# Attention scores in products of 32 rows, two heads each

**Profiler page.** The page is one execution under the profiler, slowest core; times in us unless marked ns, Lnnn a source line. Parts: engine busy times, 40 slices in busy tenths (PEclk is TensorE's granted clock), DMA queues, the critical chain, the costliest instruction groups (busy, mean ns, idle before and its releaser), DMA issues.

```text
span 601.5 us, 11196 instructions
## 1 busy us (share of the span) xinstructions
PE 508.0 (84%) x3136; PEld 298.3 (50%) x3137; DVE 346.4 (58%) x941; ACT 238.9 (40%) x515; POOL 314.3 (52%) x517
## 2 busy tenths in 40 slices
PE   6599979989974169999999991867799999889996
PEld 5384434469754123443444440433344898745654
DVE  0136767977797833333334322688799576564543
ACT  0003445744553024334433430323576446754431
POOL 0016976866494033344334421457675575568885
PEclk9799988999995569999999997899799699989999
DMA  4369800000011211111111101240000000000000
GB/s 163 110 230 420 349 1 2 0 1 1 1 45 40 71 27 38 44 35 44 44 35 44 41 22 58 70 149 8 1 2 1 1 0 1 2 1 24 15 23 21
DMA packets 15190, 32.80 MB, mean 55 GB/s; under 512 B 4056, under 2 KB 9159, under 8 KB 14006
## 3 DMA queue, kind: packets, MB, share of 16 engines
q1 hardware_dynamic: 13046, 26.62, 12.6%
q0 software_dynamic: 2112, 5.79, 3.2%
HBM read 27.05 MB, written 5.36 MB: 54 GB/s over the span
## 4 chain that ended last, share of the span: by engine, by line
PE 65%; DVE 11%; POOL 8%; issue 7%; DMA 3%; SPq 3%; ACT 2%; DVEq 1%; POOLq 0%; ACTq 0%
PE psum L1535 19%; PE psum L1564 10%; PE psum L610 8%; PE psum L752 5%; PE psum L315 4%; PE psum L733 3%; PE psum L1544 3%; PE psum L480 3%; SPq L258 2%; DMA scr<-expert_outputs 2%; PE psum L835 2%; POOL rstd L410 2%; PE psum L1525 2%; PE psum L591 2%; PE psum L603 1%
## 5 line engine op out<-in xcount | busy, mean ns | idle before, releaser
L1535 PE MATMUL psum<-w_gu,work 128*64 (+1 forms) x264 | 130.4, 619 | 3.3 <-ACT work L1346 1.4
L1535 PE MATMUL psum<-scr,work 128*64 128x512 f32 x176 | 86.8, 618 | 0.0
L1310 POOL DMA_INDIRECT expert_outputs<-work,dst_u x22 | 34.7, 1575 | 71.9 <-DVE work L1418 71.9
L1535 PEld LDWEIGHTS psum<-w_gu,work 128*64 128x64 f32 (+1 forms) x264 | 37.8, 155 | 53.7 <-issue 49.4
L1564 PE MATMUL psum<-w_dn,work 128*64 (+1 forms) x264 | 63.4, 383 | 0.8 <-ACT work L1371 0.8
L555 POOL TENSOR_TENSOR work<-work,headmask_sb 128x296 f32<-128x296 f32 x66 | 51.3, 805 | 23.6 <-ACT work L525 23.6
L480 PE MATMUL psum<-wqkv_sb,work 128*111 128x512 f32 (+1 forms) x176 | 62.2, 499 | 0.3 <-ACT work L439 0.3
L1371 ACT ACTIVATE work<-psum 128x512 f32<-128x512 f32 (+1 forms) x33 | 19.1, 579 | 99.8 <-PE psum L1544 99.8
L610 PE MATMUL psum<-work 128*37 128x296 f32 x264 | 54.3, 454 | 2.4 <-DVE work L555 2.4
L406 POOL TENSOR_TENSOR veps<-mv,epsv 111x1 f32<-111x1 f32 x22 | 9.6, 435 | 74.5 <-DVE mv L351 74.1
L718 POOL TENSOR_TENSOR work<-v_all,imgmask_sb 111x256 f32<-111x256 f32 x66 | 38.5, 613 | 18.4 <-PE psum L752 18.4
(11 more groups left out here) (176 smaller groups left out, 1042.0 us busy)
## 6 DMA issues: line engine op xcount, KB each, us to landing
w_gu<-gate_up SPq DMA_DIRECT2D x9, 1024.0 KB, 16.0
w_dn<-down SPq DMA_DIRECT2D x9, 512.0 KB, 17.2
w_gu<-patches SPq DMA_DIRECT2D x11, 333.0 KB, 3.0
scr<-expert_outputs SPq DMA_DIRECT2D x10, 222.0 KB
wqkv_sb<-wqkv SPq DMA_DIRECT2D x2, 768.0 KB, 5.8
expert_inputs<-scr SPq DMA_DIRECT2D x11, 111.0 KB
out<-work SPq DMA_DIRECT2D x10, 111.0 KB
w_gu<-tok_w SPq DMA_DIRECT2D x2, 384.0 KB, 4.0
```

The costliest lines, as they stand in the source:

```text
L1310: pool.indirect_dma_start(ys_d[:, :], bass.IndirectOffsetOnAxis(dst_u[:, i:i + 1], 0), yv[s], None).then_inc(ys[s], 16)
L1535: mm = T.matmul(b_[r0:r0 + HR, :], xT[s][:, c * R + r0:c * R + r0 + HR], w_, start=c == 0, stop=c == 1)
```

**Old kernel.**

| what | value |
|---|---|
| time, median of 3 | 601.23 us (601.09 to 606.31) |
| profiled execution, its own time | 603.32 us |
| its span in the trace | 601.5 us, mean granted TensorE clock 0.919 |
| busy: PE / DVE / ACT / POOL | 508.0 / 346.4 / 238.9 / 314.3 us |
| chain that ended last, score products (L610) | 8% of the span |
| L610 PE, score products, x264 | 54.3 us |
| L555 POOL, spreading of f = 1, x66 | 51.3 us |

**Computes.**

```python
scores = jnp.einsum('bhqd,bhkd->bhqk', q, k) * scale      # b: 32 images, h: 16 heads, 37 x 37, d = 16
scores = jnp.where(j > i, -jnp.inf, scores)               # causal
weights = jax.nn.softmax(scores, axis=-1)
out = jnp.einsum('bhqk,bhkd->bhqd', weights, v)
```

**Change tried.** Each score product now takes 32 rows (two heads) in place of 128 (eight heads). The block-diagonal holds two blocks in place of eight and ScalarE alone writes it, four scaled copies per tile with a mask of even and odd heads. The 8 heads of one f lie in 4 row groups r = 2 n + j; bank n of PSUM holds row groups 2n and 2n + 1, so a tile has two banks of 444 columns in place of three of 296. The products of j = 0 are all awaited before those of j = 1. VectorE subtracts a tile in one instruction, and GpSimd does nothing in this stage.

```diff
-    sbank = lambda s, b: bank[2 + G * s + b]
+    sbank = lambda s, b: bank[2 + 2 * s + b]
...
-                def spread_act(t, s):
+                def spread(t, s):
                     act.wait_ge(tre, base + t + 1)
-                    b4 = kblk[s][:, 0:HH * W].rearrange("p (b h q) -> p b h q", b=G, h=HH)
-                    k3 = qkT[s][:, 2 * W:3 * W].rearrange("p (b q) -> p b q", b=G)
-                    for hd in range(ACT_HEADS):
-                        ins = A.activation(b4[:, :, hd, :], k3, ACT.Copy, scale=headmask_sb[:, hd:hd + 1])
+                    if later(t, 2):
+                        act.wait_ge(scd, base + t - 1)
+                    for f in range(2):
+                        k3 = qkT[s][:, (2 + f) * W:(3 + f) * W].rearrange("p (b q) -> p b q", b=G)
+                        b4 = kblk[s][:, f * 2 * W:(f + 1) * 2 * W].rearrange("p (h b q) -> p b h q", b=G, h=2)
+                        for hd in range(2):
+                            ins = A.activation(b4[:, :, hd, :], k3, ACT.Copy, scale=pairmask_sb[:, hd:hd + 1])
                     ins.then_inc(bla, 1)
...
-            def spread(eng, t, s, f, first, done):
...
...
-                    for b in range(G):
-                        ins = V.tensor_tensor(o4[:, b, :, :], s4(s)[:, b, :, :],
-                                              m3[:, b, :].unsqueeze(2).broadcast_to([SR, HH, Q]), ALU.subtract)
-                    ins.then_inc(sbd, 1)
+                    V.tensor_tensor(scr[0:SR, ds(t * SCR, SC)].rearrange("p (b h k) -> p b h k", b=2, k=Q), s4(s),
+                                    mx[s].rearrange("p (b h) -> p b h", b=2).unsqueeze(3).broadcast_to(
+                                        [SR, 2, G * 4, Q]), ALU.subtract).then_inc(sbd, 1)
...
-                    for b in range(G):
-                        T.matmul(sbank(s, b)[:, 0:HH * Q], selq_sb[:, :], causal_sb[:, :],
+                    for b in range(2):
+                        T.matmul(sbank(s, b)[:, 0:BW], selq_sb[:, :], causal_sb[:, :],
                                  start=True, stop=False, skip_group_check=True)
                     pe.wait_ge(bla, base + t + 1)
-                    for f, blocks in ((0, bl0), (1, bl1)):
-                        pe.wait_ge(blocks, base + t + 1)
+                    for j in range(2):
                         for b in range(G):
-                            k0 = (f * G + b) * HH * Q
-                            mm = T.matmul(sbank(s, b)[f * HALF:f * HALF + Q, 0:HH * Q],
-                                          qkT[s][:, f * W + b * Q:f * W + (b + 1) * Q],
-                                          kblk[s][:, k0:k0 + HH * Q],
-                                          start=False, stop=f == 1, skip_group_check=True)
+                            for f in range(2):
+                                for n_ in range(2):
+                                    r = 2 * n_ + j
+                                    rows_ = slice(32 * r, 32 * r + 32)
+                                    o3 = sbank(s, n_)[f * HALF:f * HALF + Q, j * 2 * W:(j + 1) * 2 * W]
+                                    k3 = kblk[s][rows_, f * 2 * W:(f + 1) * 2 * W]
+                                    own = lambda a: a.rearrange("p (h b k) -> p h b k", h=2, b=G)[:, :, b, :]
+                                    mm = T.matmul(own(o3), qkT[s][rows_, f * W + b * Q:f * W + (b + 1) * Q],
+                                                  own(k3), start=False, stop=True, skip_group_check=True)
+                        if j == 0:
+                            mm.then_inc(first_rows_scored, 1)
+                            pe.wait_ge(first_rows_scored, base + t + 1)
                     mm.then_inc(scd, 1)
```

More of the change, by code:

```diff
@@ L52 @@
 EPS = 1e-5
-ACT_HEADS = 4
+BW = 4 * W
 A_COLS = 2 * D + 4 * W + 12 * D
@@ L61, with build @@
 NEG = -3.0e38
-def build(nc, patches, tok_w, rows, ident, rope, headmask, imgmask, causal, selq, tri, cumtri,
+def build(nc, patches, tok_w, rows, ident, rope, pairmask, imgmask, causal, selq, tri, cumtri,
           thresholds, iota, pair_tile, padding, wqkv, wo, router, router_bias, gate_up, down,
@@ L150, in build @@
         rope_sb = sb("rope_sb", [W, 2, DK])
-        headmask_sb = sb("headmask_sb", [128, HH])
+        pairmask_sb = sb("pairmask_sb", [128, 2])
         imgmask_sb = sb("imgmask_sb", [W, G + 2])
-        causal_f = sb("causal_f", [Q, HH * Q])
+        causal_f = sb("causal_f", [Q, BW])
         selq_f = sb("selq_f", [Q, 128])
-        causal_sb = sb("causal_sb", [Q, HH * Q], bf16)
+        causal_sb = sb("causal_sb", [Q, BW], bf16)
         selq_sb = sb("selq_sb", [Q, 128], bf16)
@@ L237, in build @@
         CONSTS = [(rows_sb[:, :, :], rows), (ident_sb[:, :], ident), (rope_sb[:, :, :], rope),
-                  (headmask_sb[:, :], headmask), (imgmask_sb[:, :], imgmask), (causal_f[:, :], causal),
+                  (pairmask_sb[:, :], pairmask), (imgmask_sb[:, :], imgmask), (causal_f[:, :], causal),
                   (selq_f[:, :], selq), (tri_sb[:, :], tri), (cumtri_sb[:, :], cumtri),
@@ L493, in attention @@
             take = area()
-            kblk = [take(128, 2 * HH * W) for _ in range(2)]
+            kblk = [take(128, 4 * W) for _ in range(2)]
             take = area(C_COLS)
             mx = [take(SR, G * HH) for _ in range(2)]
-            cp, tr, tre, bl0, bl1, bla, scd, mxd, sbd = (
-                shared(x) for x in ("b_qk", "b_transposed", "b_qkT", "b_block0", "b_block1",
-                                    "b_block_act", "b_scores", "b_max", "b_sub"))
+            cp, tr, tre, bla, first_rows_scored, scd, mxd, sbd = (
+                shared(x) for x in ("b_qk", "b_transposed", "b_qkT", "b_block", "b_first_rows", "b_scores", "b_max", "b_sub"))
             tbb = bank[0:2]
-            sbank = lambda s, b: bank[2 + G * s + b]
-            s4 = lambda s: psum[0:SR, (2 + G * s) * BANK:(2 + G * s + G) * BANK].rearrange(
-                "p (b n) -> p b n", b=G)[:, :, 0:HH * Q].rearrange("p b (h k) -> p b h k", h=HH)
+            sbank = lambda s, b: bank[2 + 2 * s + b]
+            s4 = lambda s: psum[0:SR, (2 + 2 * s) * BANK:(4 + 2 * s) * BANK].rearrange(
+                "p (b n) -> p b n", b=2)[:, :, 0:BW].rearrange("p b (h k) -> p b h k", k=Q)
             def a_over(eng):
@@ L525, in turn @@
                     A.activation(qkT[s], tbb[s][:, 0:4 * W], ACT.Copy).then_inc(tre, 1)
-                def spread_act(t, s):
+                def spread(t, s):
                     act.wait_ge(tre, base + t + 1)
-                    b4 = kblk[s][:, 0:HH * W].rearrange("p (b h q) -> p b h q", b=G, h=HH)
-                    k3 = qkT[s][:, 2 * W:3 * W].rearrange("p (b q) -> p b q", b=G)
-                    for hd in range(ACT_HEADS):
-                        ins = A.activation(b4[:, :, hd, :], k3, ACT.Copy, scale=headmask_sb[:, hd:hd + 1])
+                    if later(t, 2):
[5 more added lines that the diff above has]
+                            ins = A.activation(b4[:, :, hd, :], k3, ACT.Copy, scale=pairmask_sb[:, hd:hd + 1])
                     ins.then_inc(bla, 1)
                 turn(0, 0)
-                spread_act(0, 0)
+                spread(0, 0)
                 def body(t, s, k):
@@ L542, in body @@
                     if exists(t + 1, NT):
-                        spread_act(t + 1, 1 - s)
+                        spread(t + 1, 1 - s)
                 over(act, NT, body, head=2, tail=2)
-            def spread(eng, t, s, f, first, done):
[L548 to L553, removed]
-                for b in range(G):
[L555 to L563, removed]
             @part("vector")
@@ L567, in _ @@
                 a_over(dve)
-                spread(dve, 0, 0, 0, ACT_HEADS, bl0)
                 def body(t, s, k):
-                    if exists(t + 1, NT):
-                        spread(dve, t + 1, 1 - s, 0, ACT_HEADS, bl0)
                     dve.wait_ge(scd, base + t + 1)
@@ L575, in body @@
                     dve.wait_ge(mxd, base + t + 1)
-                    m3 = mx[s].rearrange("p (b h) -> p b h", b=G)
-                    o4 = scr[0:SR, ds(t * SCR, SC)].rearrange("p (h b k) -> p b h k", h=HH, b=G)
-                    for b in range(G):
-                        ins = V.tensor_tensor(o4[:, b, :, :], s4(s)[:, b, :, :],
-                                              m3[:, b, :].unsqueeze(2).broadcast_to([SR, HH, Q]), ALU.subtract)
-                    ins.then_inc(sbd, 1)
+                    V.tensor_tensor(scr[0:SR, ds(t * SCR, SC)].rearrange("p (b h k) -> p b h k", b=2, k=Q), s4(s),
+                                    mx[s].rearrange("p (b h) -> p b h", b=2).unsqueeze(3).broadcast_to(
+                                        [SR, 2, G * 4, Q]), ALU.subtract).then_inc(sbd, 1)
                 over(dve, NT, body, head=2, tail=1)
@@ L1698, in host_arrays @@
     a["rope"] = np.tile(np.stack([np.concatenate([c, c], 1), np.concatenate([-s, s], 1)], 1), (G, 1, 1)).astype(f)
```

(4 more changed lines are left out.)

**Forecast.** TensorE in the score stage was taken to bound the kernel: a period near 2.65 us, 0.5 us less, over 22 tiles saves 11 us, plus about 1 us from earlier starts, giving 589.5 us, range 580 to 608.

**After the run.** The edit cost 1.8% of the run time.

The changed kernel takes 614.38 us (median of 4, 612.83 to 614.61), against 602.56 us for the kernel before over the same four rounds: 1.0177 times as long, 95% interval 1.0145 to 1.0209. It is slower by about 1.8%. The ratios in this document leave out executions more than 1.5% above the fastest of the same kernel; the medians keep them.

What follows compares the result with a forecast made beforehand.

Steps and rivals of the forecast that it cites:

- TensorE sets the pace; VectorE and ScalarE stay below it at about 2.3 us: Score stage: TensorE sets the tile's period; VectorE and ScalarE, about 2.2 us each, put a floor of about 2.3 us under it.
- Transposes and masks stay at 1.0 us a tile: TensorE, score stage: transposes unchanged and about the same mask columns (three of 296 become two of 444), some 1.0 us.
- its 2.65: Score stage: the predicted new period of one steady tile, near 2.65 us, 0.5 us less than 3.16.
- The 48 small instructions take 1.45 us, the wait 0.2 us: TensorE, score products: 24 products as 48 instructions, partly side by side, about 30 ns each, 1.45 us, plus 0.2 us waiting.
- The wait is worth 0.2 us: TensorE, score products: the new wait in the middle of each tile's products adds 0.2 us to the period.
- The first tile's scores start about 1 us earlier in each layer: Score stage entry: the first tile starts earlier in each layer, about 1 us gained on top of the 11 us.
- The forecast ended at the score stage: Scope of the prediction: 22 tile periods, 11 in each of two layers, were said to carry the whole effect.
- The way to a slower kernel: Score products don't overlap: 48 at 52 ns, 2.5 us; period 3.7 us, kernel about 613 us; slower by over 1%: 0.18.

**Why the prediction was wrong.**

The forecast was 589.5 us, faster by some 12 us; the kernel takes 614.38 us, slower by 1.8%. The main cause is TensorE's granted clock: with products of 32 rows it stays at 0.50 (1.2 GHz) from the first tile to the last of the score stage, and for the first 17 us of the next stage. The kernel before was back at 1.00 after two tiles of the first layer and one of the second. A tile of the changed kernel takes 3.74 us at 0.50; entered at 1.00, as long as that held, it took 2.22 us, where the kernel before takes 3.16. The wait between the two halves of the products is 0.77 us of the 3.74.

- **TensorE sets the pace; VectorE and ScalarE stay below it at about 2.3 us.** Right. VectorE's two operations took 1.08 us each, and with the clock held up by extra products ahead of the stage tiles did run at 2.22 us, a little under that floor.
- **Transposes and masks stay at 1.0 us a tile.** This is the step that failed: the sum has no term for TensorE's clock. It took their durations from steady tiles of the kernel before, at full clock, and carried the clock over with them, though the first two tiles of the same stage showed what half the clock costs. They took 1.78 us (0.93 and 0.85), which is 0.78 of the 1.09 us by which the tile missed its 2.65. At full clock they took 1.01 us again (0.53 and 0.48).
- **The 48 small instructions take 1.45 us, the wait 0.2 us.** Measured together 1.95 us at half clock, and 1.21 us at full clock, so at the clock that was assumed the term was on the safe side. Side by side on different rows the products did run: with all of them put on the same 32 rows the pace went from 40 to 70 ns per instruction and the kernel to 642.0 us. The page "TensorEngine Tiling (Array Packing)" of the Trainium skill, under "Key Properties", says that tiles of the array can load weights and multiply in parallel; this case agrees, 40 against 70 ns.
- **The wait is worth 0.2 us.** Too little at the clock that came: taking it out, with half of the products sent to banks of their own, brought the 48 instructions from 1.95 to 1.19 us and the kernel to 594.6 us, 16 of these 20 us in the score stages; with the wait back and the banks left, 615.3 us. What it costs at full clock was not tried by itself.
- **The first tile's scores start about 1 us earlier in each layer.** Right in kind, 0.7 us in size: from the end of the rotation to the first product 1.86 us in place of 2.57 in the first layer, 1.90 in place of 2.58 in the second.
- **The forecast ended at the score stage.** The next stage, with unchanged code, is 5.5 us longer in the first layer and 2.1 us in the second, more than the score stages themselves lost (2.1 us for both layers together): its first 17 us ran at 0.50. How much of that the score stage handed on is not shown. With the same products taken over all 128 rows the first layer's score stage ended at 1.00, and the clock still fell 4 us later and the next stage took 38.1 us, as in the changed kernel; in the kernel before it fell there in the second layer.
- **The way to a slower kernel.** Its 613 us, from small products that don't overlap, is nearly the measured time, and its 3.7 us nearly the measured tile, but that is luck. It had the products at 52 ns each at full clock; they went at 40 ns, at half the clock. And it put the loss into the score stages, where 2.1 us of it lay.

That the rows are what matters for the clock rests on runs that changed little else. With the same 24 products, the same wait and the same width, but over 128 rows, the clock reached 1.00 within two tiles and the kernel took 599.1 us. Over one and the same group of 32 rows it stayed 0.50, although the products streamed for 3.4 of 5.2 us. With one wide product of 128 rows added to each tile, whose result nothing reads, it rose too, and the kernel with more work took 595 to 609 us. And entered at full clock, the stage lost it in its fourth tile in the first layer and after the third in the second. Numbers of rows between 32 and 128 were not tried, nor the weight loads apart from the products. The page "TensorE: Matmul & The Clock Gate" of the Trainium skill says, under "What's actually happening", that "the default state is throttled, and activity releases the throttle". The runs agree in that wide products raised the clock. Being recorded as busy was not enough here: TensorE was so for 4.82 to 4.91 of each 5.00 us of the steady stage, at a clock of 0.50.

It took both costs to lose the gain. Over both layers the score stages took 78.3 us before and 80.4 with the change. With the clock up and the wait in place (products over 128 rows) they took 70.5 us, with the clock down and the wait gone 64.4. At the 2.22 us that the tiles had at full clock the 22 tiles would have saved about 21 us (22 times 3.16 less 2.22), an estimate from the chain of three tiles.

**What to carry to other kernels.**

When a change replaces products over all rows by small ones on a part of the rows, forecast it at both clock levels: take every TensorE term of the stage, also the untouched ones, at full and at half speed, and then the stage behind. Look at the granted clock before the busy share; a TensorE that seems busy all the time can be running at half its clock. A few wide products, if there is room for them, can be cheaper than none, and a wait of TensorE on itself should be priced at the clock that it will meet.

**What the hardware showed that was not expected.**

- The clock fell with no new pause of TensorE: entered at full clock, the score stage had TensorE busy 2.41 of 2.50 us both in the stretch before it fell and in that in which it fell.
- The stage behind the scores lost the clock even when it was handed over at 1.00, with the products over all 128 rows and in the second layer of the kernel before, and its time with the same code lay between 32.4 and 38.4 us.
- One added product of 0.88 us in each tile made a tile shorter, from 3.74 to 3.15 us.
- A wait of TensorE for its own products, which shows as 0.04 us in the chain, cost 0.77 us a tile: the 24 instructions on either side of it took 0.95 and 0.97 us, all 48 in one run 1.19 us, at the same clock.
